# Two attention layers over a batch of graphs: the first layer's weights on a second DMA queue, the second pair taken graph by graph, and a new order of work

**Profile.** How to read it: one execution, slowest core, us unless ns; L and a number is a source line. 1 busy time by engine, 2 the same in 40 slices (tenths; PEclk the granted TensorE clock), 3 DMA queues, 4 the chain that set the end, 5 groups by cost and what they waited for, 6 DMA issues and landing times.

```text
span 102.4 us, 1931 instructions; the slowest of 8 cores (100.0 to 102.4 us)
## 1 busy us (share of the span) xinstructions
PE 93.4 (91%) x530; PEld 78.1 (76%) x530; DVE 70.0 (68%) x271; ACT 62.1 (61%) x144; POOL 34.4 (34%) x65
## 2 busy tenths in 40 slices
PE   3994999999999999999999999999999989999840
PEld 3782989887889697898788989977778678887320
DVE  0702789769986884879782976468999673917790
ACT  5145377789969867695649777633953716366100
POOL 3123179758319304090012045005332700050400
PEclk9999999999999999999999999999999999999999
DMA  2469998860000000002000000000022002220014
GB/s 71 125 123 225 333 265 193 261 210 0 3 0 0 0 0 6 0 0 102 0 3 0 0 10 0 0 0 0 10 95 90 13 6 102 106 102 0 0 51 154
DMA packets 5666, 6.81 MB, mean 67 GB/s; under 512 B 789, under 2 KB 3862, under 8 KB 5656
## 3 DMA queue, kind: packets, MB, share of 16 engines
q1 hardware_dynamic: 5656, 6.69, 22.0%
HBM read 4.60 MB, written 2.10 MB: 65 GB/s over the span
## 4 chain that ended last, share of the span: by engine, by line
PE 74%; DMA 7%; DVE 7%; issue 3%; ACT 3%; SPq 2%; DVEq 1%; ACTq 0%
PE h_bank L920 8%; PE h_bank L923 7%; PE h_bank L921 7%; DMA adjts<-adjt_dram 7%; PE turn_bank L929 6%; PE part_bank L1057 5%; PE qkv_bank L994 5%; PE part_bank L1063 5%; PE part_bank L920 5%; PE qkv_bank L1001 4%; PE qkv_bank L995 4%; PE part_bank L923 4%; PE part_bank L921 4%; PE qkv_bank L1011 4%; PE h_bank L1084 2%
## 5 line engine op out<-in xcount | busy, mean ns | idle before, releaser
L472 ACT ACTIVATE h<-h_bank,rstd 128x512 f32<-128x512 f32 x16 | 11.0, 690 | 15.7 <-PE h_bank L923 15.5
L281 POOL TENSOR_TENSOR h<-h,const_all 128x512 f32<-128x512 f32 x8 | 10.3, 1291 | 21.4 <-ACT h L472 21.4
L920 PE MATMUL h_bank<-w_hi,h_hi 128*128 128x512 f32 x32 | 14.2, 443 | 0.3 <-DVE h_lo L706 0.3
L921 PE MATMUL h_bank<-w_lo,h_hi 128*128 128x512 f32 x32 | 12.6, 395 | 0.0
L929 PE MATMUL turn_bank<-ident,xn 128*128 128x128 f32 x64 | 10.4, 285 | 0.2 <-DVE xn L616 0.2
L994 PE MATMUL qkv_bank<-w_hi,h_hi 128*128 128x384 f32 x28 | 10.1, 359 | 0.2 <-ACT h_hi L406 0.2
L1063 PE MATMUL part_bank<-u,alpha 128*128 128x256 f32 x32 | 9.7, 401 | 0.6 <-DVE u L730 0.6
L737 DVE SCALAR_TENSOR_TENSOR hb<-part_bank,rinv,h 128x256 f32<-128x256 f32 x16 | 7.5, 478 | 3.8 <-PE part_bank L1063 3.6
L923 PE MATMUL h_bank<-w_hi,h_lo 128*128 128x512 f32 x32 | 10.0, 394 | 0.0
L1057 PE MATMUL part_bank<-p2s,alpha 128*128 128x257 f32 x32 | 9.8, 392 | 0.2 <-DVE hb L737 0.2
L995 PE MATMUL qkv_bank<-w_lo,h_hi 128*128 128x384 f32 x28 | 9.5, 338 | 0.0
(11 more groups left out here) (94 smaller groups left out, 215.2 us busy)
## 6 DMA issues: line engine op xcount, KB each, us to landing
xs<-x_dram SPq DMA_DIRECT2D x7, 256.0 KB, 7.5
out_dram<-xs SPq DMA_DIRECT2D x7, 256.0 KB, 2.0
adjts<-adjt_dram SPq DMA_DIRECT2D x8, 128.0 KB, 6.1
w_f<-w_wk_dram SPq DMA_DIRECT2D x3, 256.0 KB, 5.2
xs<-x_dram SPq DMA_DIRECT2D x2, 128.0 KB, 2.2
w_f<-wv_t_dram SPq DMA_DIRECT2D x1, 256.0 KB, 5.4
wvt_f<-w1v_t_dram SPq DMA_DIRECT2D x1, 256.0 KB, 7.0
out_dram<-xs SPq DMA_DIRECT2D x2, 128.0 KB, 1.8
```

What stands on the lines that cost most here:

```text
L281: pool.tensor_tensor(out=h01[:, p % R3, :, 0:D], in0=h01[:, p % R3, :, 0:D], in1=const_all[:, 0:D].unsqueeze(1).broadcast_to([P, G, D]), o ...
L472: act.activation(h01[:, p % R3, g], h01_bank[:, g], ACT.Copy, scale=rstd1[:, p, g:g + 1]).then_inc(h01_saved[g], 1)
L920: nc.tensor.matmul(out_, h_hi[:, c, g], w_hi_[:, c], start=c == 0, stop=False)
L921: nc.tensor.matmul(out_, h_hi[:, c, g], w_lo_[:, c], start=False, stop=False)
```

**Timings so far.**

- time, median of 3 runs (lowest to highest): 104.21 us (103.88 to 107.14)
- time of the profiled execution: 104.21 us
- its span, slowest core (all cores): 102.4 us (100.0 to 102.4)
- PE busy: 93.4 us (91%)
- DVE busy: 70.0 us (68%)
- ACT busy: 62.1 us (61%)
- POOL busy: 34.4 us (34%)
- chain that ended last: PE, DMA, DVE: 74%, 7%, 7%
- granted TensorE clock, mean of each core: 0.990 to 1.000

**Task.**

```python
h = relu(layernorm(x))
# layer 0: q, k 64 wide, v 256 wide
w = sum((q @ k.T) / 8 * adj, axis=-1)
x = x + softmax(w, over nodes) * v
h = relu(layernorm(x))
# layer 1
Xw = h @ Wv + bv
e = leaky_relu(sj[None, :] + si[:, None] + ab)   # sj, si: Xw times two vectors
alpha = A * exp(e);  T = alpha / rowsum(alpha)   # A is all of adj
H = h @ Wk[0] + (T @ h) @ Wk[1] + (T @ T @ h) @ Wk[2] + biases
x = x + relu(H)
```

**Modification.**

- `load_wqk` and `load_wv` are issued by ACT, at the head of its list, instead of by SP. SP's list of loads becomes: x of pair 0 by graph, adjacency 0, x of pair 1 by graph, x 2, adjacency 1, W2, the fold's weights, x 3, biases, W0 and W1, and the rest.
- Pair 1 in layer 0 is worked graph by graph, with semaphores of its own: statistics, mean and centring on DVE (`second_norm`), transposes into the two banks that pair 0 used (`second_turn`), and the split into high and low part.
- `center1` moves from ACT to DVE, where one instruction per graph subtracts the mean and applies ReLU; `negate_mean1` is gone.
- The lists of all engines have a new order. The warm-ups go from `warm_up` counts of 4, 1, 1, 8, 4 to 4, 1, 2, 4, 2 (each count is two matmul records in the trace).

```diff
@@ SP
-            load_w0()
             load_adjt(0)
-            load_x(1)
+            load_second_x(0)
+            load_second_x(1)
             load_x(2)
+            load_adjt(1)
             load_w2()
             load_fold()
-            load_adjt(1)
             load_x(3)
@@ POOL
             deviation0(0)
+            deviation0(1)
             split_w0()
-            deviation0(1)
             deviation0(2)
+            sum_biases()
             split_w2()
...
@@ ACT
+            def load_wqk():
+                act.dma_start(w0_f[:, :, 0:E2], wqk_t.rearrange("(c p) e -> p c e", p=P)).then_inc(wqk_in, 16)
+            def load_wv():
+                act.dma_start(w0_f[:, :, E2:QKV], wv_t.rearrange("(c p) e -> p c e", p=P)).then_inc(wv_in, 16)
+            def split_second_h0(g):
+                act.wait_ge(second_turned[g], 1)
+                act.activation(h0_hi[:, 1, :, g], first_turn_h[g][:, :, g], ACT.Copy).then_inc(second_hi[g], 1)
-            def center1(p):
...
+            load_wqk()
+            load_wv()
             first_h0(0)
             first_h0(1)
             save_first_qk(0)
             save_first_qk(1)
+            split_second_h0(0)
             split_w0(0)
             split_w0(1)
+            softmax_exp(0)
             save_first_v(0)
+            split_second_h0(1)
+            split_w2()
             save_first_v(1)
-            softmax_exp(0)
-            center0(1)
-            split_w2()
             center0(2)
-            split_h0(1)
-            center1(0)
...
@@ DVE
+            def second_norm(g):
+                dve.wait_ge(x_second[g], 16)
+                dve.bn_stats(out=stats0[:, 1, g], in_=xs[:, 1, g]).then_inc(second_stats[g], 1)
+                dve.wait_ge(second_stats[g], 1)
+                dve.memset(carrier_second[:, g:g + 1], 0.0)
+                dve.bn_aggr(out=mv0[:, 1, g], in_=stats0[:, 1, g]).then_inc(second_mv[g], 1)
+                dve.wait_ge(second_mv[g], 1)
+                dve.tensor_scalar(out=xn0[:, 1, g], in0=xs[:, 1, g], scalar1=mv0[:, 1, g, 0:1], scalar2=0.0,
+                                  op0=ALU.subtract, op1=ALU.max).then_inc(second_xn[g], 1)
+            def split_second_h0(g):
+                dve.wait_ge(second_hi[g], 1)
+                dve.tensor_tensor(out=h0_lo[:, 1, :, g], in0=first_turn_h[g][:, :, g],
+                                  in1=h0_hi[:, 1, :, g].bitcast(F32), op=ALU.subtract).then_inc(second_lo[g], 1)
-            def negate_mean1(p):
+            def center1(p):
+                if p >= R2:
+                    dve.wait_ge(tr1_done, p - R2 + 1)
                 dve.wait_ge(mv1_ready, p + 1)
+                for g in range(G):
+                    last = dve.tensor_scalar(out=xn1[:, p % R2, g], in0=xs[:, p, g], scalar1=mv1[:, p, g, 0:1],
+                                             scalar2=0.0, op0=ALU.subtract, op1=ALU.max)
+                last.then_inc(xn1_ready, 1)
...
             first_norm(0)
             first_norm(1)
+            second_norm(0)
+            scores(0)
+            split_second_h0(0)
+            second_norm(1)
+            score_bias(0)
             split_w0()
-            scores(0)
-            statistics0(1)
-            score_bias(0)
-            moments0(1)
             statistics0(2)
             softmax(0)
...
@@ PE
+            def second_turn(g, **free):
+                (turn0_free, turn1_free)[g](**free)
+                pe.wait_ge(second_xn[g], 1)
+                turn(first_turn_h[g], xn0[:, 1], (g,)).then_inc(second_turned[g], 1)
...
             first_qk(0)
             first_qk(1)
-            warm_up(1)
-            first_v(0)
-            adjacency_k(0, 1)
-            adjacency_k(0, 0)
-            first_v(1)
-            scores_to_rows(0, first=1)
-            warm_up(8)
-            softmax_to_columns(0)
-            warm_up(4)
-            transpose_xn0(1, x1=1)
-            fold_logit_weights(first=1)
-            qkv_hi(1, 1)
-            qkv_hi(1, 0)
...
+            adjacency_k(0, 0)
+            adjacency_k(0, 1)
+            warm_up(2)
+            second_turn(0, first=1)
+            warm_up(4)
+            scores_to_rows(0, second=1)
+            warm_up(2)
+            first_v(0)
+            second_turn(1, first=1)
+            first_v(1)
+            softmax_to_columns(0)
+            qkv_hi(1, 0)
+            qkv_lo(1, 0)
+            qkv_hi(1, 1)
+            transpose_xn0(2, x1=1)
+            adjacency_k(1, 0)
+            qkv_lo(1, 1)
+            fold_logit_weights(second=1)
...
```

More of the change, by code:

```diff
@@ L115, in build @@
         x_first = sem_g("x_first")
-        x_in = [None] + [sem(f"x_in{p}") for p in range(1, PAIRS)]
+        x_second = sem_g("x_second")
+        x_in = [None, None] + [sem(f"x_in{p}") for p in range(2, PAIRS)]
         adjt_in = [sem(f"adjt_in{p}") for p in range(PAIRS)]
@@ L335, in _ @@
             deviation1(4)
+            add_biases(2)
             logit_bias(2)
+            deviation1(5)
+            deviation1(6)
+            add_biases(3)
             logit_bias(3)
-            deviation1(5)
-            add_biases(2)
+            add_biases(4)
             logit_bias(4)
[L341 to L344, removed]
             deviation1(7)
             add_biases(5)
+            logit_bias(5)
             logit_bias(6)
+            logit_bias(7)
             add_biases(6)
-            logit_bias(7)
             add_biases(7)
@@ L393, in center0 @@
                     act.wait_ge(first_turned, G)
-                if p > R2:
-                    act.wait_ge(tr0_done, p - R2)
-                act.wait_ge(nm0_ready, p)
+                if p == R2 + 1:
+                    for g in range(G):
+                        act.wait_ge(second_turned[g], 1)
+                if p > R2 + 1:
+                    act.wait_ge(tr0_done, p - R2 - 1)
+                act.wait_ge(nm0_ready, p - 1)
                 for g in range(G):
@@ L493, in _ @@
             split_h0(2)
+            save_qkv(1, 1)
+            center0(3)
             split_w01()
[L495 to L500, removed]
+            split_h0(3)
+            split_h1(0)
+            split_logit_weights()
             save_qkv(2, 0)
             save_qkv(2, 1)
-            leaky_logits(0)
+            save_constants()
+            softmax_exp(1)
+            save_p2(0, 0)
@@ L504, in _ @@
+            center0(4)
+            save_h01(0, 1)
+            save_qkv(3, 0)
             center0(5)
[L505 to L508, removed]
             split_h0(4)
-            center1(1)
-            save_qkv(3, 0)
             save_qkv(3, 1)
             center0(6)
-            softmax_exp(2)
+            save_h01(0, 0)
             center0(7)
             split_h1(1)
+            save_p2(0, 1)
+            softmax_exp(2)
             save_qkv(4, 0)
+            save_p2(1, 1)
@@ L534, in _ @@
+            split_h0(5)
+            split_h1(2)
             save_qkv(5, 1)
             softmax_exp(4)
+            save_qkv(5, 0)
+            split_h1(3)
+            save_h01(2, 0)
+            save_p2(2, 0)
             save_h01(2, 1)
+            split_h0(6)
+            save_p2(2, 1)
+            split_h0(7)
+            leaky_logits(2)
+            edge_exp(2)
+            save_h01(3, 0)
+            save_qkv(6, 1)
+            softmax_exp(5)
+            save_qkv(6, 0)
+            save_p2(3, 1)
@@ L537, in _ @@
+            split_h1(4)
+            save_qkv(7, 0)
+            save_qkv(7, 1)
+            softmax_exp(6)
+            save_h01(4, 0)
+            save_p2(4, 1)
+            split_h1(5)
+            softmax_exp(7)
             save_h01(3, 1)
-            save_p2(2, 0)
-            center1(4)
-            softmax_exp(5)
             save_p2(3, 0)
[L542 to L547, removed]
@@ L565, in _ @@
-            save_p2(5, 0)
-            edge_exp(4)
-            save_h01(4, 1)
+            save_h01(5, 1)
+            leaky_logits(4)
+            edge_exp(4)
+            save_h01(5, 0)
+            split_h1(6)
+            save_p2(5, 0)
+            save_p2(5, 1)
+            split_h1(7)
+            save_p2(6, 1)
+            save_p2(6, 0)
             leaky_logits(5)
             edge_exp(5)
[L570 to L573, removed]
@@ L617, in first_norm @@
                                   op0=ALU.subtract, op1=ALU.max).then_inc(first_xn, 1)
+            def second_norm(g):
[11 more added lines that the diff above has]
+                                  in1=h0_hi[:, 1, :, g].bitcast(F32), op=ALU.subtract).then_inc(second_lo[g], 1)
             def statistics0(p):
-                if p > R2:
-                    dve.wait_ge(mv0_ready, p - R2)
                 if p == R2:
                     dve.wait_ge(first_mv, G)
+                if p == R2 + 1:
+                    for g in range(G):
+                        dve.wait_ge(second_mv[g], 1)
+                if p > R2 + 1:
+                    dve.wait_ge(mv0_ready, p - R2 - 1)
                 dve.wait_ge(x_in[p], 16)
@@ L696, in moments1 @@
```

(245 more changed lines are left out.)

244 lines of the change are left out of this document (78 added, 166 removed).

**After the run.** New time over old: 1.0441, so slower.

The changed kernel took 108.99 us (median of 4 runs, 108.73 to 109.59), the kernel before 104.52 us beside it. The ratio is 1.0441, 95% interval 1.0359 to 1.0522: slower by 4.4%.

What follows compares the result with a forecast made beforehand. TensorE was taken to bound the kernel. A QKV run starting about 4 us early, less 0.95 us for the fold and about 1 us for new gaps, was put at net 2.3 us: 101.8 us, range 99.9 to 104.2.

Steps and rivals of the forecast that it cites:

- The step that the stretch from 30 us on can hardly shrink: From 30 to 50 us TensorE is busy 19.91 of 20.00 us, so time can come only from ahead of it.
- The added load of DVE: Centring of eight second layers on DVE, whose results TensorE needs soonest after the start: some 4 to 5 us more.
- The step that the adjacency, issued where W_qk was, lands near 5.5 us and scores start near 7.7: At the front, 384 KB of weights leave the adjacency's way; scores start near 7.7 instead of 10.09, 2.4 us less.
- The step that the second pair no longer waits for x1 of the first: Ahead of the dense QKV matmuls, which start near 11.5 to 12.5 us instead of 16.41, about 4 us early.
- The 0.95 us for the fold in the dense run: The product of the logit weights moves from TensorE's waiting time into the dense QKV run, costing 0.95 us.
- About 1 us for new gaps: Loss from DVE's added centring, needed by TensorE soonest after the start, and from loads still arriving until 23 us.
- The rival: Queues slow each other and first x, TensorE waits for DVE: front gains 1, rest loses 2 to 3; slower: chance 0.05.

**Why the prediction was wrong.**

The forecast was 101.8 us with 0.05 for slower; the change took 108.99 us. Main cause: the new front makes TensorE wait, and behind such waits it worked at half speed (239 ns for a warm-up matmul that takes 122), on seven of eight cores at about 12 us and on some again at about 22 us. With nothing changed but warm-up matmuls in those waits, ahead of the first products and ahead of the transposes of pair 3, the ratio to the kernel before fell from 1.0441 (1.0359 to 1.0522) to 1.0124 (1.0016 to 1.0231), in medians from 108.99 to 105.25 us. That is 3.2 of the 4.4 per cent.

Not all of it is TensorE's speed. Filling the early waits also let DVE compute x1 of pair 0 (its x after the first layer) before POOL's additions, which had held DVE's instruction; with POOL's additions alone made to wait, the ratio was 1.0227. The traces tell the parts: the stretch from the first adjacency product to the first QKV product of pair 1, which x1 cannot touch, went from 7.27 to 6.22 us with the early waits filled; the hold of x1 cost about 1.1 us on three of eight cores of the changed kernel; the later fall of the clock cost 1.3 us on each of the four cores that it hit with the early waits filled. Below, the start is that of the first QKV product of pair 1, and the dense run goes from there to TensorE's last matmul.

- The step that the stretch from 30 us on can hardly shrink, and that time comes only from ahead of it: right. From 30 to 90 us TensorE is busy 60.00 us, against 59.38. The added load of DVE, 5.9 us where 4 to 5 were forecast, cost nothing there.
- The step that the adjacency, issued where W_qk was, lands near 5.5 us and scores start near 7.7: this failed. Its mean first product began at 9.08 us, before at 9.10. The 3.7 us that the transfer of W_qk took were used for the adjacency's: issued at 1.64 us, it took 7.85 us on the one core where TensorE waited for it, about as long as before (7.43), and no adjacency transfer of any core took less than 4.5. On the other seven cores the product followed the query and key products, late with x on most of them. I treated the two queues as independent, and took x of pair 0 as landing undisturbed. Graph 1 started 1.7 us later on the mean and up to 3.1 us later. In the kernel before, moving the weights to ACT's queue alone made it 1.7% slower. With the weights moved back alone, the changed kernel was still 3.4% slower than before, so this is a part and not the main cause.
- The step that the second pair no longer waits for x1 of the first, so that the QKV run starts at 11.5 to 12.5 us: the wait is gone, as forecast, but the start failed: the gain was given back ahead of it. It was 16.35 us on the mean (13.61 to 17.69), against 15.37 before. From the softmax's transpose to the QKV run it took 2.91 us and takes 0.15 us. But the transposes of pair 1, its norm on DVE, warm-ups and V products stand ahead of the softmax in lists that are executed in order. From the adjacency's product to the softmax's transpose it took 3.36 us and takes 7.12 us. I summed what left the chain and did not sum what the new lists put on it. Even with TensorE kept fast the whole stretch from adjacency to QKV is 6.21 us, against 6.27: the new front gains nothing there.
- TensorE's speed, on which nothing was said: durations from a fast TensorE were used for one that had new idle time in front. The same warm-up matmul took 239 ns at 12 us, against 122 ns before. Filling the early waits alone brought the mean start from 16.35 to 15.13 us. The order matters too: with only the weights moved in the kernel before, TensorE waited for x and slowed as well, but was fast again by the adjacency's product, and the stretch from there to the QKV run kept its length (6.30 against 6.27 us).
- The 0.95 us for the fold in the dense run: right in size (0.95 us in the trace after).
- About 1 us for new gaps: mis-sized. With the clock kept up the run is 84.05 us against 82.10. The fold is 0.95 of that, and the wait for pair 3's centring of 0.9 us (there filled with matmuls) the rest, to 0.1 us. So far that is the forecast 1 us. On top came what I had not: x1 of pair 0 held by POOL to 2.4 to 2.8 us on three cores, and a granted clock of 0.50 for 3 to 4 us after the pause on some cores (four of eight with the early waits filled, one of eight in the trace of the changed kernel), which makes a run of 84.0 us one of 85.4 us.
- The rival named the two queues, the first x and TensorE's waits for DVE, and put the time at 105.5 us. Its direction was right. It lacked the clock and POOL's hold on DVE, and was given too small a chance. For a sum whose every gain lay in the first 15 us, where x, weights, adjacency and four engines' lists meet, 0.05 was not earned.

Left over: with the waits filled the kernel is still 1.2% slower. Its start is 0.5 us earlier on the mean (14.83 against 15.37) and its run 1.95 us longer, together 1.4 us. The fold and the wait in the dense run account for it by the trace; no run took them out alone. Nor was it shown why x is late on three cores with the weights on SP, nor why a pause of the same length cost some cores their clock and others not.

**What to carry to other kernels.**

Before you take a wait off a chain, write down the in-order list of each engine up to the point that you want earlier, with durations, and sum what now stands ahead; here 2.8 us were won behind the softmax and 3.8 us lost before it. Treat a wait of TensorE of about 1 us in its first 25 us as possibly dearer than its length (here 0.9 us of waiting cost four of eight cores 1.3 us more), and compare the time of one repeated matmul, since the clock column may not show it. Loads on a second queue took from the first one here: give another queue only what is not needed before what it delays.

**What the hardware showed that I had not expected.**

- After pauses of 0.9 us in a stretch in which TensorE was otherwise busy, the granted clock fell to 0.50 on four of eight cores, and stayed low for 3 to 4 us (between 18 and 26 us, in the kernel with more warm-ups ahead of the first products); the four others had the same pause and stayed at 1.00. With eight matmuls in the pause it fell on none.
- A DVE instruction of one element took 1.26 us, and one of two elements per partition 1.28 us, beside a POOL tensor_tensor of 1.26 to 1.27 us, and 0.15 us without it; each ended within 0.02 us of POOL's. The alternative that loads held DVE is ruled out for the first, which ran at a DMA share of 0.00.
- The landing of the first x differs between the cores of one execution: the statistics of graph 1 started at 3.82 to 3.93 us in the kernel before and at 4.17 to 6.94 us in the changed one. With the weights back on SP's queue it was 3.93 to 5.48 us, so the second queue is not all of it.
